# TensorE multiplies the identity in the waits at a routed stage's end, and VectorE's subtraction of weights waits for GpSimd's last product

**Profiler page.** How to read it: one execution, slowest core, us unless ns; L and a number is a source line. 1 busy time by engine, 2 the same in 40 slices (tenths; PEclk the granted TensorE clock), 3 DMA queues, 4 the chain that set the end, 5 groups by cost and what they waited for, 6 DMA issues and landing times. The chain is left out here.

```text
span 1418.2 us, 28358 instructions
## 1 busy us (share of the span) xinstructions
PE 1323.9 (93%) x8475; PEld 1099.6 (78%) x8475; DVE 1073.8 (76%) x2567; ACT 943.0 (66%) x3181; POOL 910.6 (64%) x1101
## 2 busy tenths in 40 slices
PE   9999788896799999999999999999999978999992
PEld 4445566663489999999999899998998855889881
DVE  4899758897788888888998888888888857444443
ACT  3997447775588887888887777777777746332331
POOL 3996227774078677786887766766767844455542
PEclk9999979998999999999999999999999999999996
DMA  9421110000101102002011020020100248576664
GB/s 342 155 116 64 36 46 1 2 2 1 60 1 38 54 1 98 2 21 78 24 55 59 1 90 2 1 90 2 38 9 24 73 146 331 136 170 162 162 161 134
DMA packets 55160, 105.85 MB, mean 75 GB/s; under 512 B 5052, under 2 KB 33668, under 8 KB 52708
## 3 DMA queue, kind: packets, MB, share of 16 engines
q1 hardware_dynamic: 46100, 84.90, 17.4%
q0 software_dynamic: 7488, 10.23, 4.5%
q10 hardware_dynamic: 1424, 8.91, 1.5%
HBM read 75.58 MB, written 28.44 MB: 73 GB/s over the span
## 5 line engine op out<-in xcount | busy, mean ns | idle before, releaser
L1869 ACT ACTIVATE pr_<-ps,neg_ 128x128 f32<-128x128 f32 x512 | 180.9, 365 | 64.8 <-DVE neg_ L2004 64.8
L1886 ACT ACTIVATE y<-ps,invsm 128x128 bf16<-128x128 f32 x512 | 145.9, 368 | 61.8 <-PE ps L1784 61.5
L1939 POOL TENSOR_TENSOR rstd<-var,half 128x6 f32<-128x6 f32 x128 | 172.4, 1347 | 10.1 <-POOL var L1934 0.2
L1950 POOL TENSOR_TENSOR z<-t,m 128x512 fp32r<-128x512 f32 x128 | 148.6, 1161 | 3.3 <-DVE t L2030 3.3
L1934 POOL TENSOR_TENSOR var<-stat,deps 128x6 f32<-128x6 f32 x128 | 25.8, 202 | 184.3 <-DVE stat L1984 184.3
L1766 PEld LDWEIGHTS ps<-qkt 128*128 128x128 f32 x1024 | 134.0, 191 | 10.3 <-ACT qkt L1853 2.7
L1795 PE MATMUL ps<-phi,z 128*128 128x256 f32 x512 | 138.2, 303 | 1.2 <-POOL z L1950 1.2
L1766 PE MATMUL ps<-qkt 128*128 128x128 f32 x1024 | 135.3, 275 | 2.3 <-ACT qkt L1861 2.1
L1784 PE MATMUL ps<-XT 128*128 128x256 f32 x512 | 131.8, 380 | 2.8 <-ACT XT L1877 2.8
L1943 POOL TENSOR_TENSOR pr_<-pr_,rec_ 128x512 f32<-128x512 f32 x128 | 133.3, 1042 | 1.4 <-DVE rec_ L2011 1.4
L1795 PE MATMUL ps<-plo,z 128*128 128x256 f32 x512 | 127.2, 279 | 0.0
(11 more groups left out here) (355 smaller groups left out, 4044.7 us busy)
## 6 DMA issues: line engine op xcount, KB each, us to landing
f_w_low<-w_low SPq DMA_DIRECT2D x39, 512.0 KB, 3.7
centred<-raw_weights ACTq DMA_DIRECT2D x8, 1024.0 KB, 3.9
w_low<-w_dram SPq DMA_DIRECT2D x8, 1024.0 KB, 10.7
aw_st<-centred SPq DMA_DIRECT2D x7, 1024.0 KB, 6.0
raw_weights<-wself_dram SPq DMA_DIRECT2D x4, 1024.0 KB, 13.7
raw_weights<-wcross_dram SPq DMA_DIRECT2D x4, 1024.0 KB, 14.4
w_rest<-w_dram SPq DMA_DIRECT2D x8, 512.0 KB, 3.9
w_high<-w_top SPq DMA_DIRECT2D x8, 512.0 KB, 3.0
```

The costliest lines, as they stand in the source:

```text
L1869: ins = act.activation(pr[:, u.par, h, :], bS[:, h * S:(h + 1) * S], ACT.Exp, bias=neg[:, u.par, h:h + 1], accum_out=tot[:, u.par, h:h + 1])
L1886: ins = act.activation(y[:, u.par, h * S:(h + 1) * S], bO[:, h * S:(h + 1) * S], ACT.Copy, scale=invsm[:, head:head + 1])
L1939: pool.tensor_tensor(rstd[:, u.par, 0:6], v, half[:, :], ALU.pow).then_inc(s_rstd, 1)
L1950: pool.tensor_tensor(z[:, u.par, :], t[:, u.par, :], m[:, u.par, :], ALU.subtract).then_inc(s_z, 1)
```

**Old kernel.**

- time, median of 3: 1421.21 us (1418.61 to 1423.8)
- profiled execution, own time: 1419.87 us
- its span in the trace: 1418.2 us
- TensorE busy: 1323.9 us, 93% of the span
- VectorE busy: 1073.8 us, 76%
- ScalarE busy: 943.0 us, 66%
- GpSimd busy: 910.6 us, 64%
- mean granted TensorE clock: 0.978

**Task.**

```python
# third step: every token picks one of 8 low-rank updates by a gate
x_diff = x[:, None, :, :] - select_mean_diff[None, :, None, :]
x_diff = x_diff / jnp.linalg.norm(x_diff, axis=3, keepdims=True)
score = (jnp.einsum('nds,bntd->bnts', select_weight, x_diff) ** 2).sum(axis=-1)
gate = jax.nn.sigmoid(imp_slope[None, :, None] * (score - imp_center[None, :, None]))
sel_scale = gate.max(axis=1)[..., None]
sel_idx = gate.argmax(axis=1)
...
return (1.0 - sel_scale) * x + sel_scale * mod_x_bias
# sixth step: top 2 of 8 experts, H = 256, I = 512
logits = SOFTCAP * jnp.tanh((x @ w_gate) / SOFTCAP)
probs = jax.nn.softmax(logits, axis=-1)
_, idx = jax.lax.top_k(probs, TOPK)
mask = jax.nn.one_hot(idx, E, dtype=probs.dtype).sum(-2)
weights = probs * mask
for e in range(E):
    h = jax.nn.silu(x @ w1[e]) * (x @ w3[e])
    out = out + h @ w2[e] * weights[:, e:e + 1]
```

**Change tried.** In the routed stage TensorE multiplies the identity by two copies of itself (a product of 256 columns) into a PSUM bank, and nobody reads the result: three times before the first turn, four before the second, four before the third, two before the fourth and three after it. From the third turn on the bank is another one, and a wait for VectorE's tenth residual comes first. In the expert stage VectorE waits, before the first subtraction of weights, until GpSimd has done all eight products of the map; the subtraction itself and all other work stay as they are.

```diff
-        GROUPS, WIDE, DUMMIES = B // 4, 4, (7, 5)
+        GROUPS, WIDE, DUMMIES, IDLE = B // 4, 4, (7, 5), (3, 4, 4, 2, 3)
...
+                def idle_products(bank, count):
+                    for _ in range(count):
+                        pe.matmul(bank[:, 0:2 * P], ident[:, :], ident[:, :].unsqueeze(1).to_broadcast([P, 2, P]),
+                                  start=True, stop=True)
+
                 def turn(tg):
...
-                for tg in range(NTG):
-                    turn(tg)
+                idle_products(ps[3], IDLE[0])
+                turn(0)
+                idle_products(ps[3], IDLE[1])
+                turn(1)
+                pe.wait_ge(s_x, 10)
+                idle_products(ps[4], IDLE[2])
+                turn(2)
+                idle_products(ps[4], IDLE[3])
+                turn(3)
+                idle_products(ps[4], IDLE[4])
...
+                dve.wait_ge(s_values, 4 * B // CHUNK)
                 experts.split_low(dve, 1)
                 dve.wait_ge(s_map, 2 * B // CHUNK)
```

**Estimate beforehand.** It took TensorE's half-rate clock around the routed stage's end, and GpSimd's slow last product at the map, to be on the path: 3.0 + 1.8 = 4.8 us off 1421.2 us, so 1416.4 us, range 1411.5 to 1420.0.

**After the run.** Run time went down by 0.64%.

The kernel takes 1413.48 us (median; 1412.29 to 1413.91), the kernel before 1422.36 us in the same comparison (1418.61 to 1424.22), six executions of each. The medians lie 8.9 us apart. The ratio is 0.9936, 95% interval 0.9923 to 0.995, which is 7.1 to 11.0 us.

The account below looks back on a forecast made before the run.

Parts of the forecast that it names:

- That the products fit into the waits: Routed stage's end: four identity products cost about 1.8 us at 2.4 GHz, under 2.04 us of idleness, so delay no turn.
- The term of the boundary: Routed stage's end into the next stage: last turn and both projection groups shorter at the full clock, about 3.0 us gained.
- The last turn and the boundary: Routed stage's end: last turn about 0.9 us shorter, of which the three closing products may take back 0.3.
- the first projection group: Next stage's start: first projections, with keys and values, about 1.6 us shorter at the full clock.
- The second group: Next stage's start: another 1.6 us if the clock holds across the boundary and the wait between groups, counted half.
- The term of the map: Expert stage: POOL's last product no longer beside VectorE's subtraction; map ends about 2.0 us earlier, 1.8 us remain.
- The sum: Whole kernel: 3.0 + 1.8 = 4.8 us off 1421.2 us.
- The fall of the clock in spite of the products: Routed stage's turns: identity products cost twice as much, turns slip about 6.5 us, time about 1426 us; slower given 0.04.
- the fall at the boundary: Boundary to the next stage: clock drops, only 2.6 us gained, 1418.6 us; called more likely than the slower case.

**Why the prediction was right, and where its sizes were not.**

**The main cause of the gain is that the identity products keep TensorE's clock at 1.00 into the next stage.** With the identity products alone the kernel took 1415.0 us, 6.4 us less than the median of the kernel before (5.4 us by the ratio, 3.6 to 7.1), where the whole change gave 8.9 us. All three traces with these products have the granted clock at 1.00 from the first turn to the third group of projections, and 19.15 to 19.16 us between the two; eight records of projections take 1.13 us there, and 2.05 us at 0.50. The three traces of kernels whose routed stage is that of the kernel before have stretches at 0.50 there, and take 23.46, 22.24 and 21.18 us: 4.3, 3.1 and 2.0 us more. So 2.0 to 4.3 us of the gain are seen at this place; where the products bring the rest of the 5.4 to 6.4 us is not shown. The second cause is GpSimd's last product: with VectorE's wait alone the kernel was 2.0 us faster by the ratio (0 to 4.0; 2.8 us between the medians), and the trace has 2.04 us at the map.

**That the products fit into the waits: right.** They were put at about 1.8 us for four; four took 1.89 us, and the turn behind them still waited 0.31 us for ScalarE. The Trainium skill, "TensorE: Matmul & The Clock Gate", section "What's actually happening", says that the low clock is the default and activity releases it; the traces agree, with 0.50 between the turns where the waits were idle and 1.00 where they were filled.

**The term of the boundary: 3.0 us foreseen, 4.3 us against the trace that it was worked out from.** The last turn and the boundary gave 0.54 us, near the 0.6 us that were counted, and the first projection group 1.7 us, near the 1.6 us. The second group was counted at half, 0.8 us, in case the clock fell in between; it gave 2.1 us, with the products behind it. The doubt was about the right thing: without the three closing products the second group went back to 2.04 us, and about 2.1 us of the 4.3 us were lost. These three cost 0.32 us and hold the clock for the stage behind them. But the size itself varies from one execution to the next: in a second trace of the kernel before the second group ran at the full rate already, and in the trace with VectorE's wait alone the first one did, which leaves 2.0 and 3.1 us to be gained. That 3.0 us lie amid the three values is in part luck, since the prediction knew one of them.

**The term of the map: right, 1.8 us foreseen, 2.04 us by the trace.** The product went from 2.75 to 0.71 us, and the subtraction, delayed by the wait, was done when the map was. Filling TensorE's wait there with products, and leaving the slow product, brought nothing (ratio 0.9962 with and without, each 0.995 to 0.9975), so it is the product's length that counts. In the second trace of the kernel before the product took 0.70 us as it was, because a low clock had made TensorE late and the subtraction was over; there this place lost more by the clock than the product costs. The Trainium skill, "SBUF — State Buffer", section "SBUF: two separate sides", says that VectorE and GpSimd share a port pair, that an operation of VectorE with two SBUF inputs and one of GpSimd that reads SBUF take it in turn for a whole instruction, and that the other one is blocked. The trace agrees: the product ended at 1188.85, 0.56 us after the subtraction, and the subtraction itself took 2.77 us beside GpSimd and 2.29 us alone.

**The sum: 4.8 us foreseen, 6.3 us at the two places, 8.9 us between the medians.** The prediction sized its terms by one execution of the kernel before and took them off a median; what sets that execution apart from the median one is the step that it left out. That execution, at 1419.87 us, was 2.5 us faster than the median of the comparison. Over all its 63 executions the kernel before has a median of 1421.6 us, so about 0.8 us of the 8.9 us is the chance of six executions. They lie between 1417.5 and 1426.2 us, and those of the kernel after, six, between 1412.3 and 1413.9 us. The second trace of the kernel before, at 1424.12 us, has a span 11.3 us longer than that of the kernel after, and only 2.0 us of it at the stage boundary: 1.1 us are at the end of the causal stage, 6.4 us at the map and behind it, where the clock was 0.50 for over 12 us, and 2.1 us at the last adds to HBM. The prediction has no term for these. Its own gains come to 5.6 us at most, which is 1415.6 us, so no step of it stands for the lower part of its range, down to 1411.5 us, in which the measured 1413.48 us lie: that the range held is luck as much as working.

**What stays open: why the executions of the whole change are so even.** The products alone gave 1414.9 to 1417.3 us in five executions, the wait alone 1415.9 to 1425.5 us in twelve, and with the products and TensorE also busy at the map there were executions up to 1419.2 us in nine, one of which lost 1.6 us at the end of the causal stage, with the clock at 0.60. Six executions are few, and no experiment isolates it. The two parts alone add up to 9.2 us by their medians and to 7.4 us by their ratios, and both agree with the whole within the intervals, so no further gain of the two together is shown.

**The ways to another time.** The fall of the clock in spite of the products did not happen: in the trace it is 1.00 in every stretch from the first turn to the third projection group. Nor did the fall at the boundary; with the three closing products left out it did, in the one trace of that kernel.

**What to carry to other kernels.**

Look at the granted clock of each stretch and not at its mean: a mean of 0.978 hid 20 us at half rate, in part of which TensorE was the engine that others waited for. Take more than one trace of the kernel before, as the same program lost 4.3 us at one place in one execution and 2.0 us in another. Short idle gaps can be filled with products that nobody needs, if the trace says how long they are and what one costs, and some belong behind the last real work, to hold the clock into the next stage. And where a GpSimd operation is on the path, try to keep VectorE's operations on two SBUF tiles out of its way, even if VectorE then stands idle for a microsecond: here it stood idle for 1.25 us, and the map ended 2.04 us earlier.

**What the runs showed of the hardware that was not expected.**

- The same work didn't bring the clock back each time. The last two turns, 3.91 us of unbroken work, ran at 0.50 in both traces of the kernel before; in the trace with VectorE's wait alone, whose work there is the same, the stretch of 178 to 180 us has 0.70 and the next 1.00. With three products behind the turns and none between them it was 0.71 and then 1.00, and it held over the boundary. That kernel was no faster for it (ratio 1.0003), since the clock then fell at the start of the attention stage and at the map.
- The same wait of 1.85 us at the map left the clock at 1.00 in the first trace of the kernel before and took it to 0.69 in the stretch behind it in another kernel. What a gap costs can't be read from its length alone.
- One kernel without any change spread over 8.7 us (1417.5 to 1426.2) in 63 executions. Two of them were traced. The second lost 2.3 us less at the stage boundary than the first, 1.1 us more at the end of the causal stage and 4.4 us more at the map, all with the clock at 0.50 there for a shorter or longer time, and 1.7 us more at the last adds to HBM.
